# Group sums of the experts accumulated with tokens on partitions, without turning them, in a retention and mixture-of-experts kernel

## The diff under test

The down projections of groups 0 to 2 take the hidden values, tile by tile, as the stationary operand and the weights as the moving one, so that the sum stands with tokens on partitions: one product of 512 columns becomes four of 128. The bias product is split in the same way. The copy of the sum (`sums`, ScalarE), the four transposes (`y_t`, TensorE) and the buffer `YS` go; `result` (VectorE) adds the residual as soon as the sum is done. The update of the state after the last pair goes, on TensorE and on VectorE. The orders of all engines and the table `PLACE` are laid out anew. The core of the diff:

```diff
-            def sums(g):
-                act.wait_ge(down.sem, down.at(g, E))
-                if g:
-                    act.wait_ge(yt.sem, yt.at(g - 1))
-                act.copy(YS[:, :], place("down_proj", g)).then_inc(y_sb.sem, 1)
-
...
             def result(g):
-                dve.wait_ge(yt.sem, yt.at(g))
+                dve.wait_ge(down.sem, down.at(g, E))
...
             mix(3, 7)
-            result(2)
             final(3)
...
+                src = HB[:, 0, :] if k == 0 else HG[:, k % RING, :]
                 if k == E:
                     pe.wait_ge(ct_sb.sem, ct_sb.at(g))
                     if g == 0:
                         pe.wait_ge(db_lo.sem, 1)
-                    pe.matmul(place("down_proj", g), DBX[0:EX0, :], CT[0:EX0, g % 2, :], start=False, stop=False)
-                pe.matmul(place("down_proj", g), DW[:, e * P:(e + 1) * P], HB[:, 0, :] if k == 0 else HG[:, k % RING, :], start=(k == 0),
-                          stop=(k == E)).then_inc(down.sem, 1)
-
-            def y_t(g):
-                pe.wait_ge(y_sb.sem, y_sb.at(g))
+                    for m in range(TILES):
+                        t = slice(m * P, (m + 1) * P)
+                        pe.matmul(place("down_proj", g)[:, t], CT[0:EX0, g % 2, t], DBX[0:EX0, :], start=False, stop=False)
                 for m in range(TILES):
-                    last = pe.transpose(place("down_proj", g)[:, m * P:(m + 1) * P], YS[:, m * P:(m + 1) * P], IDN[:, :])
-                last.then_inc(yt.sem, 1)
+                    t = slice(m * P, (m + 1) * P)
+                    last = pe.matmul(place("down_proj", g)[:, t], src[:, t], DW[:, e * P:(e + 1) * P], start=(k == 0 and m == 0),
+                                     stop=(k == E and m == TILES - 1))
+                last.then_inc(down.sem, 1)
...
             down_last(3, 7)
             pe.wait_ge(mixed.sem, TILES * 7)
-            bias(3, 0)
-            after(hid, 3, 8)
             bias(3, 1)
-            y_t(2)
             down_last(3, 8)
```

More of the change, by code:

```diff
@@ L198, in retention_moe_kernel @@
         HG = sb("HG", [P, RING, GC])
-        YS = sb("YS", [P, GC])
         YM = sb("YM", [P, GC])
@@ L239, in retention_moe_kernel @@
         mixed, last_half, tail = (sig(n) for n in ("mixed", "last_half", "tail"))
-        y_sb, yt, outs = sig("y_sb"), sig("yt"), sig("outs")
+        outs = sig("outs")
         stored = [sig(f"stored{g}") for g in range(GROUPS)]
@@ L458, in _ @@
             rstd1(0)
+            low_x(1)
             square_eps(0, 0)
-            low_x(1)
+            low_x(2)
             rstd1(1)
             square_eps(0, 1)
-            low_x(2)
             fold_norm()
+            rstd1(2)
             low_x(3)
-            rstd1(2)
             low_experts()
             rstd1(3)
-            square_eps(1, 0)
+            low_x(4)
             rms(0, 0)
             normalize_out(0, 0)
-            low_x(4)
-            rstd1(4)
-            square_eps(1, 1)
             rms(0, 1)
             normalize_out(0, 1)
+            square_eps(1, 0)
+            square_eps(1, 1)
             rstd2(0, 0)
-            square_eps(2, 0)
+            rstd1(4)
+            rstd2(0, 1)
             rms(1, 0)
             normalize_out(1, 0)
-            rstd2(0, 1)
+            square_eps(2, 0)
+            square_eps(2, 1)
             rms(1, 1)
             normalize_out(1, 1)
-            square_eps(2, 1)
             rstd2(1, 0)
-            square_eps(3, 0)
             rms(2, 0)
             normalize_out(2, 0)
+            square_eps(3, 0)
             rstd2(1, 1)
+            square_eps(3, 1)
             rms(2, 1)
-            square_eps(3, 1)
             normalize_out(2, 1)
             rstd2(2, 0)
+            rstd2(2, 1)
             rms(3, 0)
             normalize_out(3, 0)
-            rstd2(2, 1)
-            rstd2(3, 0)
             rms(3, 1)
             normalize_out(3, 1)
+            rstd2(3, 0)
             rstd2(3, 1)
@@ L621, in _ @@
             gates(0, 0)
+            values(0, 0)
             qk_sb(0, 0)
             gates(0, 1)
-            values(0, 0)
+            values(0, 1)
             x1_hi(3)
-            values(0, 1)
             split_experts()
-            qk_sb(0, 1)
             values(1, 0)
@@ L631, in _ @@
             squares(0, 0)
-            split_biases()
+            qk_sb(0, 1)
             gates(1, 0)
             gates(1, 1)
-            values(2, 0)
[L636 to L640, removed]
+            split_biases()
+            qk_sb(1, 0)
+            x1_hi(4)
+            gates(2, 0)
+            squares(0, 1)
+            qk_sb(1, 1)
+            gates(2, 1)
+            transposed_out(0, 0)
+            qk_sb(2, 0)
+            values(2, 0)
             values(2, 1)
-            qk_sb(1, 1)
-            qk_sb(2, 0)
-            gates(2, 1)
             squares(1, 0)
-            values(3, 0)
             qk_sb(2, 1)
-            gates(3, 0)
             transposed_out(0, 1)
             x2_hi(0, 0)
+            values(3, 0)
+            gates(3, 0)
             squares(1, 1)
-            transposed_out(1, 0)
+            x2_hi(0, 1)
             gates(3, 1)
             values(3, 1)
[L655 to L658, removed]
+            transposed_out(1, 0)
             exps(0)
@@ L662, in _ @@
             hidden(0, 2)
+            hidden(0, 3)
+            squares(2, 0)
             transposed_out(1, 1)
-            hidden(0, 3)
             hidden(0, 4)
+            comb_rows(0)
+            comb_sb(0)
             x2_hi(1, 0)
             hidden(0, 5)
+            hidden(0, 6)
+            squares(2, 1)
             transposed_out(2, 0)
-            comb_rows(0)
-            hidden(0, 6)
-            comb_sb(0)
             hidden(0, 7)
-            squares(2, 1)
+            hidden(0, 8)
             x2_hi(1, 1)
-            hidden(0, 8)
+            qk_sb(3, 0)
+            qk_sb(3, 1)
+            exps(1)
+            transposed_out(2, 1)
+            x2_norm(2, 0)
             hidden(1, 0)
             hidden(1, 1)
+            x2_hi(2, 0)
+            comb_rows(1)
+            comb_sb(1)
             squares(3, 0)
-            transposed_out(2, 1)
+            x2_norm(2, 1)
+            x2_hi(2, 1)
             hidden(1, 2)
-            x2_norm(2, 0)
-            exps(1)
-            x2_hi(2, 0)
+            squares(3, 1)
             hidden(1, 3)
+            exps(2)
             transposed_out(3, 0)
             hidden(1, 4)
-            comb_rows(1)
-            comb_sb(1)
-            x2_norm(2, 1)
+            transposed_out(3, 1)
             hidden(1, 5)
             hidden(1, 6)
-            x2_hi(2, 1)
             hidden(1, 7)
[L694 to L701, removed]
             comb_rows(2)
             comb_sb(2)
+            hidden(1, 8)
+            hidden(2, 0)
+            hidden(2, 1)
             hidden(2, 2)
-            transposed_out(3, 1)
             hidden(2, 3)
+            x2_norm(3, 0)
             hidden(2, 4)
+            x2_norm(3, 1)
+            x2_hi(3, 0)
+            x2_hi(3, 1)
             hidden(2, 5)
-            x2_norm(3, 1)
-            x2_hi(3, 1)
             hidden(2, 6)
@@ L714, in _ @@
             hidden(2, 8)
-            sums(1)
             hidden(3, 0)
             hidden(3, 1)
-            sums(2)
-            comb_sb(3)
             hidden(3, 2)
             hidden(3, 3)
+            comb_sb(3)
             hidden(3, 4)
@@ L960, in _ @@
             stats1(0, 1)
+            low_w(1)
             rotate(0, 0)
-            low_w(1)
             rotary(0, 1)
             stats1(1, 0)
+            stats1(1, 1)
+            rotary(1, 0)
+            masked(0, 0)
             rotate(0, 1)
-            stats1(1, 1)
-            masked(0, 0)
-            rotary(1, 0)
+            state(0, 0)
+            rotary(1, 1)
+            rotate(1, 0)
+            gate_out(0, 0)
             stats1(2, 0)
             stats1(2, 1)
-            stats1(3, 0)
-            state(0, 0)
-            gate_out(0, 0)
+            masked(0, 1)
+            state(0, 1)
             mean_squares(0, 0)
[L975 to L980, removed]
+            state(1, 0)
+            rotate(1, 1)
             rotary(2, 0)
-            rotate(1, 1)
+            gate_out(0, 1)
+            mean_squares(0, 1)
             rotate(2, 0)
-            gate_out(0, 1)
             rotary(2, 1)
             masked(1, 0)
-            mean_squares(0, 1)
-            state(1, 0)
             add_attention(0, 0)
-            state(1, 1)
+            rotate(2, 1)
             stats2(0, 0)
-            state(2, 0)
-            rotate(2, 1)
+            stats1(3, 0)
+            stats1(3, 1)
+            normalize2(0, 0)
+            rotary(3, 0)
             gate_out(1, 0)
-            mean_squares(1, 0)
-            rotary(3, 0)
-            normalize2(0, 0)
-            masked(1, 1)
-            rotate(3, 0)
             add_attention(0, 1)
@@ L1002, in _ @@
             stats2(0, 1)
+            masked(1, 1)
+            state(1, 1)
```

(422 more changed lines are left out.)

## What the kernel has to compute

```python
x = x + retention(layernorm(x))             # causal, decayed scores; per-head RMS norm; gate; Wo
xf = layernorm(x)
shared = silu(xf @ sh_up_w + sh_up_b) @ sh_down_w + sh_down_b
scores = softmax(xf @ gate_w.T)
comb = top-2 weights of scores, divided by their sum, 0 elsewhere      # tokens x 8
h = silu(einsum('nd,edh->neh', xf, up_w) + up_b)
ye = einsum('neh,ehd->ned', h, down_w) + down_b
out = x + einsum('ned,ne->nd', ye, comb) + shared
```

## Baseline

| What | Value |
|---|---|
| Time, median of 3 runs (lowest, highest) | 132.98 us (132.47, 133.07) |
| The profiled execution's own time | 132.56 us |
| Its span in the profile | 130.8 us |
| TensorE matmuls (PE) busy | 125.0 us, 96% of the span, 1341 instructions |
| TensorE weight loads (PEld) busy | 99.0 us, 76% |
| VectorE (DVE) busy | 103.8 us, 79% |
| ScalarE (ACT) busy | 68.8 us, 53% |
| GpSimd (POOL) busy | 51.6 us, 39% |
| Chain that ended last, by engine | PE 82%, DVE 7%, DMA 4%, ACT 2% |

### Profiler output for the unedited kernel

The page is one execution under the profiler, slowest core; times in us unless marked ns, Lnnn a source line. Parts: engine busy times, 40 slices in busy tenths (PEclk is TensorE's granted clock), DMA queues, the critical chain, the costliest instruction groups (busy, mean ns, idle before and its releaser), DMA issues.

```text
span 130.8 us, 3553 instructions
## 1 busy us (share of the span) xinstructions
PE 125.0 (96%) x1341; PEld 99.0 (76%) x1341; DVE 103.8 (79%) x314; ACT 68.8 (53%) x136; POOL 51.6 (39%) x78
## 2 busy tenths in 40 slices
PE   5999999999999999899999999999999999999990
PEld 5788998988999987588875776666566577799980
DVE  2499999999998989966999886898619379757781
ACT  3448799481627359384393587224435344454420
POOL 6649999915952095521964203005304000000000
PEclk9999999999999999999999999999999999999999
DMA  3999980000000000006930029600198000320005
GB/s 100 320 357 366 343 327 15 5 3 5 8 0 0 5 0 5 0 5 219 292 143 0 0 70 321 261 0 0 25 301 321 0 8 0 103 60 0 0 5 160
DMA packets 9893, 13.58 MB, mean 104 GB/s; under 512 B 1378, under 2 KB 7036, under 8 KB 9876
## 3 DMA queue, kind: packets, MB, share of 16 engines
q1 hardware_dynamic: 9172, 12.82, 29.8%
q10 hardware_dynamic: 704, 0.52, 1.2%
HBM read 12.25 MB, written 1.10 MB: 102 GB/s over the span
## 4 chain that ended last, share of the span: by engine, by line
PE 82%; DVE 7%; DMA 4%; ACT 2%; issue 1%; SPq 1%; DVEq 0%
PE bU L1287 12%; PE bA L1194 7%; PE bM L1287 5%; PE bA L1263 4%; DMA ROT<-rotary_tables 4%; PE bU L1109 4%; PE bA L1162 4%; PE bU L1110 3%; PE bU L1111 3%; PE bU L1213 3%; PE bA L1109 2%; PE bA L1111 2%; PE bA L1110 2%; PE bA L1188 2%; PE bY L1109 2%; PE bY L1110 2%
## 5 line engine op out<-in xcount | busy, mean ns | idle before, releaser
L423 POOL TENSOR_TENSOR RR<-SS,NHALF 128x8 f32<-128x8 f32 x8 | 13.2, 1652 | 19.7 <-DVE SS L795 19.7
L907 DVE TENSOR_TENSOR HG<-CB,HB 128x512 f32<-128x512 f32 x24 | 16.8, 739 | 0.8 <-ACT HB L568 0.6
L1287 PE MATMUL bU<-HG,DW 128*128 128x512 f32 x32 | 15.2, 592 | 0.0
L568 ACT ACTIVATE HB<-bA,UB 128x512 f32<-128x512 f32 x13 | 8.9, 686 | 8.4 <-PE bA L1111 8.1
L543 ACT ACTIVATE SQ<-bA 128x512 f32<-128x512 f32 x8 | 4.8, 600 | 11.4 <-PE bA L1194 11.3
L775 DVE TENSOR_TENSOR SC<-bA,MASK 128x512 f32<-128x512 f32 x16 | 10.2, 679 | 0.6 <-PE bA L1162 0.4
L437 POOL TENSOR_SCALAR VE<-MV 128x2 f32<-128x2 f32 x8 | 2.9, 365 | 18.2 <-DVE MV L820 18.2
L568 ACT ACTIVATE HB<-bU,UB 128x512 f32<-128x512 f32 x12 | 8.1, 683 | 3.1 <-PE bU L1111 2.7
L1287 PEld LDWEIGHTS bU<-HG,DW 128*128 128x128 f32 x32 | 6.0, 189 | 4.5 <-issue 3.1
L1194 PE MATMUL bA<-V,SC 128*64 128x64 f32 x256 | 9.2, 225 | 0.0
L430 POOL TENSOR_TENSOR OG<-OGR,RR 128x512 f32<-128x512 f32 x8 | 8.9, 1107 | 0.5
(11 more groups left out here) (229 smaller groups left out, 359.8 us busy)
## 6 DMA issues: line engine op xcount, KB each, us to landing
CB<-scratch SPq DMA_DIRECT2D x12, 512.0 KB, 5.5
ROT<-rotary_tables SPq DMA_DIRECT2D x8, 256.0 KB, 5.0
X<-x SPq DMA_DIRECT2D x8, 128.0 KB, 5.2
out<-OUT SPq DMA_DIRECT2D x7, 128.0 KB, 1.9
CB<-xt SPq DMA_DIRECT2D x3, 256.0 KB, 5.2
UW<-upw SPq DMA_DIRECT2D x1, 576.0 KB, 5.7
DW<-dnw SPq DMA_DIRECT2D x1, 576.0 KB, 4.8
W<-wqkvg ACTq DMA_DIRECT2D x3, 128.0 KB, 3.2
```

The source lines that it names most:

```text
L423: pool.tensor_tensor(RR[:, n], SS[:, n], NHALF[:, 0:2 * H], ALU.pow).then_inc(rr.sem, 1)
L568: act.activation(HB[:, k, :], place("up_proj", g, k), ACT.Silu, bias=UB[:, e:e + 1]).then_inc(hid.sem, 1)
L907: dve.tensor_tensor(HG[:, k % RING, :], CB[:, k - 1, :], HB[:, k, :], ALU.mult).then_inc(gated.sem, 1)
L1287: pe.matmul(place("down_proj", g), DW[:, e * P:(e + 1) * P], HB[:, 0, :] if k == 0 else HG[:, k % RING, :], start=(k == 0), stop=(k == E)) ...
```

## On the chip

New time over old: 1.0078, so slower.

The change makes the kernel slower: 133.83 us against 132.64 us before (medians of 12 runs each), a ratio of 1.0078 with a 95% interval of 1.0061 to 1.0095. The profiled execution took 133.24 us, the fastest of the twelve, with a span of 131.5 us, so the trace shows 0.7 us of the loss and the typical run some 0.5 us more.

A forecast was written before the change was run, and what follows sets the result against it. TensorE, busy 96% of the span, was taken as the bound: 0.81 + 0.69 - 1.32 - 0.36 = -0.18 us, and -0.48 us with a 0.3 us wait removed. That gave 132.4 us, range 130.9 to 134.0 us.

The forecast's parts named there:

- Splitting the products, 27 x 0.03 us, and the biases, 0.69 us: TensorE, groups 0 to 2: four 128-column pieces take 0.89 us against 0.86 us, adding 0.81 us; split biases add 0.69 us.
- Turning (1.32 us) and last state update (0.36 us) come off the path: TensorE: three turnings of group sums, 3 x 0.44 us, and the last state update, 0.36 us, go and shorten the path.
- The tail gives nothing beyond the turning: Kernel's end: the last mixing takes 1.13 us, bias and last product no longer, so no gain beyond the turning already counted.
- The new order takes away a wait of 0.3 us and brings none: Middle of the kernel: the new order removes TensorE's one wait there, 0.3 us, moving the net from -0.18 to -0.48 us.
- The strongest way to the other side: Last group's attention moves late, VectorE nearly full to 50 us: two new TensorE waits of 1.13 us, 135.0 us; slower: 0.25.
- The sums: Totals stated for the whole kernel: 132.4 us with the net of -0.48 us, and 135.0 us with two new TensorE waits.

## Looking back

### Why the prediction was wrong

The prediction was 132.4 us, a small gain, and the kernel went to 133.83 us, a ratio of 1.0078. The main cause is the new order of VectorE against GpSimd between 15 and 25 us. Three rotations of queries and keys, each with two operands in SBUF, fell on stretches in which GpSimd reads SBUF for a subtraction; they took 1.78, 1.79 and 1.30 us instead of 0.68 us, and TensorE waited 1.4 us for them. With GpSimd filling zeros for as long, instead of subtracting, the rotations took 0.68 us and the ratio fell from 1.0078 to 0.9959, 1.6 us. That is level with the 0.9966 of a kernel with the same split products whose steps are ordered as before, but for an early addition of the residual to group 2. That 0.9959 is close to the forecast, 132.4 / 132.98 = 0.9956, is luck: a gain in the tail and a late gating, neither of them forecast, are in it. Point by point:

- **Splitting the products, 27 x 0.03 us, and the biases, 0.69 us: nearly right in the old orders.** The step was to take the last group's row for the others. With the change's arithmetic in the old orders (split products, no turning, no last state update, all steps ordered and placed as before) products and biases moved TensorE's end by 1.57 us more than before (how far each instruction moves it, added up); 1.50 us was forecast. Not counted were 0.33 us in three up projections that directly follow split products. In the change itself products and biases took 3.07 us more, 26.95 us against 23.88 us: 0.5 us of it went when the late gating was put ahead, and products behind matmuls on part of the array took 1.09 us instead of 0.89 us. The turning of the attention's outputs, their projection and the turning of the combination weights took 1.45 us less there.
- **Turning (1.32 us) and last state update (0.36 us) come off the path: partly wrong.** From TensorE's own sum they went in full, 1.33 and 0.36 us. But before, the third turning ran beside the last mixing (125.54 to 126.67 us), and VectorE went straight on from there to the addition of group 2; TensorE, then VectorE, of the kernel before:

```profile
125.74 0.62 PE L1293 MATMUL bU<-IDN,YS 128*128 128x128 f32 x4
```

```profile
126.59 0.68 DVE L913 TENSOR_TENSOR OUT<-bU,X 128x512 f32<-128x512 f32 x1
127.19 0.41 DVE L947 TENSOR_TENSOR OUT<-bM,YM 128x256 f32<-128x256 f32 x1
```

So 0.44 us too much was credited: with the change's arithmetic in the old orders, without the turning, it is still 5.3 us from the start of the last mixing to the end, and the kernel took 133.46 and 133.78 us in two sets of runs.

- **The tail gives nothing beyond the turning: wrong.** The prediction followed TensorE to its last product and took the last mixing for the limit. It named the move of the addition of group 2 and counted nothing for it, though before that addition (0.68 us) stood behind the last mixing, and two stores of group 2, 0.88 us of issuing, stood ahead of the last group's store. Moving that one addition ahead in the old orders took the ratio from 1.0040 and 1.0076 to 0.9966. The change has this move too, and its tail is 1.1 us shorter.
- **The new order takes away a wait of 0.3 us and brings none: wrong, and this step turned the sign.** It took that wait away and brought 1.4 us for the rotations, and one for a gating that stood behind the second half of a routing; putting that gating ahead took the ratio from 1.0078 to 1.0025. The prediction looked at how much each engine does, and at TensorE's idle time, but not at what runs on GpSimd at the moment when VectorE reads two operands from SBUF.
- **The strongest way to the other side**, two new waits of TensorE on a VectorE that is nearly full up to 50 us, named the right engine and stretch. But it put the cause in the last group's attention, where the rotations held are those of groups 0 and 1, and the price at 135.0 us.
- **The sums.** 132.98 - 0.48 us is 132.5 us, and 132.98 - 0.18 + 2 x 1.13 us is 135.1 us; the stated 132.4 and 135.0 us are 0.1 us lower. Nothing hangs on it.

The Trainium skill, SBUF — State Buffer, section "Who interferes with whom", states that a VectorE instruction with two SBUF inputs contends with a GpSimd instruction that reads SBUF, and not with one that only writes it. By that rule, the traces agree on both halves: 1.78 and 1.79 us beside subtractions, 0.68 us beside fills. The same section states that the one that issues first decides who is held, and the traces agree: a rotation that began 0.08 us ahead of a subtraction took 0.68 us and the subtraction 1.76 us; one that began 0.12 us behind it took 1.72 us.

What stays open: how the two losses of the orders add up. The kernel with neither the reads nor the late gating wasn't run. Nor was the kernel before with its third turning and the addition of group 2 moved ahead, so a gain from the arithmetic alone isn't shown; TensorE's sums in the old orders, 1.57 + 0.33 - 1.33 - 0.36 = 0.2 us more, give no sign of one.

### What to carry to other kernels

An order of steps that keeps every engine as busy as before can still cost time when it moves a VectorE step with two SBUF operands onto a GpSimd step that reads SBUF: lay the two timelines side by side and see whether the long one ends a fixed time (here 0.54 to 0.55 us) after the other. Before crediting work taken from the busiest engine at the end of a kernel, follow the last data through the other engines' orders and the store queue. Separate a change of arithmetic from a change of order: here the first, together with one addition moved, gave 0.34%, and the second cost 1.1%.

### What the runs showed of the hardware that was not expected

- Standing longer saves a held instruction nothing: VectorE's rotation of 512 columns ended 0.54 to 0.55 us after GpSimd's subtraction, whether it had stood 0.76 us or 1.24 us (the three cases after) or 0.44 us (before, 13.03 us after 12.48 us).
- VectorE instructions with one operand in PSUM ran at their usual 0.68 us beside a subtraction of 2.66 us (RA at 16.89 us).
- A power of 4 columns on GpSimd (RS, 19.44 us, 1.03 us long, in the kernel before) did not hold the rotation that began 0.32 us into it and took 0.68 us. The Trainium skill, SBUF — State Buffer, section "SBUF: two separate sides", states that the instruction that starts first gets the shared port pair for the whole instruction. For this small read the measurement differs, and it decides.
- In the kernel after, the same four-piece product took 1.09 us in its four places after attention, scores or state matmuls, which use part of the array's rows or columns, and 0.89 us after its own kind, 0.20 us for the change of kind.
